# Projected biases and the low-rank product of an attention kernel: moved between engines and put in another order

## What was changed

- `bk` is appended as a column (with one of zeros) to `wk`, so that one product gives `e_row` and the constant `bq . bk` (258 columns for 256).
- `z`'s bias `wq^T bk` is no longer made by one-column matmuls. A transposed `wq` and `bk` spread over all partitions are loaded; GpSimd multiplies them, and ScalarE sums each half along its rows.
- The low-rank chain begins with the small product of `lora_down` and `lora_up`, during the warm-up transposes, then goes to `down_aux`; its last product (`delta`) stands ahead of `turn(2)`.
- `make_a(0)` stands ahead of `turn(0)`, `make_a(1)` ahead of `turn(1)`.
- `bq` is widened on ScalarE instead of VectorE. Loads are added and reordered, and statistics of the second sequence are placed later on VectorE. The warm-up is 18 transposes and 5 more instead of 24.

```diff
-        e_row = sb("e_row", [PT, D])[:, :]
-        b_parts = sb("b_parts", [PT, DT + 1])
-        z_bias = b_parts[:, 0:DT]
-        e_const = b_parts[:, DT:DT + 1]
+        e_parts = sb("e_parts", [PT, K_ROW])
+        e_row = e_parts[:, 0:D]
+        e_const = e_parts[:, D:D + 1]
+        z_bias = sb("z_bias", [PT, DT])
...
-        wk_sb, wq_sb, wv_t_sb, ffn_t_sb = (s[:, i, :].rearrange("p (t n) -> p t n", t=DT) for i in range(4))
+        wq_t_sb, wq_sb, wv_t_sb, ffn_t_sb = (s[:, i, :].rearrange("p (t n) -> p t n", t=DT) for i in range(4))
+        wk_sb = s[:, 4:6, :].rearrange("p t n -> p (t n)")[:, 0:DT * K_ROW].rearrange("p (t n) -> p t n", t=DT)
...
+        WARM, WARM_ON = 18, 5
...
             load_first(0)
-            sp.dma_start(wk_sb, rows(wk)).then_inc(wk_loaded, DMA)
+            sp.dma_start(wk_sb, rows(wk_bk)).then_inc(wk_loaded, DMA)
             load_first(1)
+            sp.dma_start(down_aux_sb, down_aux).then_inc(down_aux_loaded, DMA)
             sp.dma_start(wq_sb, rows(wq)).then_inc(wq_loaded, DMA)
             sp.dma_start(wv_t_sb, rows(wv_t)).then_inc(wv_loaded, DMA)
             load_first(2)
             load_first(3)
+            sp.dma_start(wq_t_sb, rows(wq_t)).then_inc(wq_t_loaded, DMA)
+            sp.dma_start(bk_all, row_for_all(bk)).then_inc(wq_t_loaded, DMA)
+            sp.dma_start(up_aux_t, up_aux_t_in).then_inc(up_aux_loaded, DMA)
             sp.dma_start(ffn_t_sb, rows(ffn_w_t)).then_inc(ffn_loaded, DMA)
-            sp.dma_start(down_aux_sb, down_aux).then_inc(lora_loaded, DMA)
-            sp.dma_start(up_aux_t, up_aux_t_in).then_inc(lora_loaded, DMA)
             sp.dma_start(bv_all, row_for_all(bv)).then_inc(bias_loaded, DMA)
             sp.dma_start(ffn_b_all, row_for_all(ffn_b)).then_inc(bias_loaded, DMA)
...
+            pool.wait_ge(wq_t_loaded, 2 * DMA)
+            nc.gpsimd.tensor_tensor(wq_t_sb, wq_t_sb, bk_all.unsqueeze(1).to_broadcast([PT, DT, D]), ALU.mult)\
+              .then_inc(wq_bk_made, 1)
             make_rstd(0, 2)
             make_first_prod(0, 2)
             make_first_prod(0, 3)
...
+            act.dma_start(bq_col[:, :], bq_in).then_inc(bq_loaded, DMA)
+            act.dma_start(lora[:, :], lora_in).then_inc(lora_loaded, DMA)
...
+            act.wait_ge(bq_loaded, DMA)
+            for o in range(DT):
+                nc.scalar.activation(bq_wide[:, o, :], bq_col[:, o:o + 1].to_broadcast([PT, PT]), ACT.Copy)\
+                  .then_inc(bq_spread, 1)
+            act.wait_ge(rank_mm, 1)
+            nc.scalar.activation(rank_t, o_ps[1][0:DDIM, 0:UDIM], ACT.Copy).then_inc(rank_made, 1)
             make_xn(0)
+            act.wait_ge(mid_rank_mm, 1)
+            nc.scalar.activation(mid_rank, o_ps[1][0:UDIM, D:2 * D], ACT.Copy).then_inc(mid_rank_made, 1)
             act.wait_ge(wv_loaded, DMA)
             nc.scalar.activation(vf_hi[:, :, 0:D], wv_t_sb, ACT.Copy).then_inc(wv_hi_made, 1)
+            make_xn(2)
             turned_hi(0)
-            make_xn(2)
             turned_hi(1)
             act.wait_ge(a_mm, 1)
             nc.scalar.activation(a_hi[:, :, :], two(s_ps[2][:, :]), ACT.Copy, scale=SCALE).then_inc(a_hi_made, 1)
             first_v_hi(0)
+            act.wait_ge(wq_bk_made, 1)
+            for d in range(DT):
+                nc.scalar.activation(wq_t_sb[:, d, :], wq_t_sb[:, d, :], ACT.Copy, scale=SCALE,
+                                     accum_out=z_bias[:, d:d + 1]).then_inc(z_bias_made, 1)
             first_v_hi(1)
-            act.wait_ge(low_rank_mm, 1)
-            nc.scalar.activation(low_rank, RANK_BANK[0:RANK, 0:D], ACT.Copy).then_inc(low_rank_made, 1)
             make_xn(4)
-            act.wait_ge(b_parts_made, 1)
+            act.wait_ge(z_bias_made, DT)
             first_z_hi(0)
             make_xn(6)
-            act.wait_ge(mid_rank_mm, 1)
-            nc.scalar.activation(mid_rank, RANK_BANK[0:UDIM, D:2 * D], ACT.Copy).then_inc(mid_rank_made, 1)
             first_z_hi(1)
...
-            dve.wait_ge(small_loaded, DMA)
-            for o in range(DT):
-                nc.vector.tensor_copy(bq_wide[:, o, :], bq_col[:, o:o + 1].to_broadcast([PT, PT]))\
-                  .then_inc(bq_spread, 1)
...
             dve.wait_ge(e_row_mm, 1)
-            nc.vector.tensor_scalar(e_row, s_ps[3][:, 0:D], SCALE, None, ALU.mult).then_inc(e_row_made, 1)
+            nc.vector.tensor_scalar(e_parts[:, :], s_ps[3][:, 0:K_ROW], SCALE, None, ALU.mult).then_inc(e_row_made, 1)
             make_first_xn(3)
             dve.wait_ge(wv_hi_made, 1)
             nc.vector.tensor_tensor(vf_lo[:, :, 0:D], wv_t_sb, vf_hi[:, :, 0:D].bitcast(f32), ALU.subtract)\
               .then_inc(wv_lo_made, 1)
             turned_lo(0)
-            dve.wait_ge(b_parts_mm, 1)
-            nc.vector.tensor_scalar(b_parts[:, :], o_ps[1][:, 0:DT + 1], SCALE, None, ALU.mult)\
-              .then_inc(b_parts_made, 1)
             dve.wait_ge(x0_loaded[2], DMA)
...
-            dve.wait_ge(x_loaded[1], DMA)
-            make_stats(1, range(0, 2))
             first_z_lo(1)
             turned_lo(2)
             turned_lo(3)
             dve.wait_ge(ffn_loaded, DMA)
             dve.wait_ge(delta_mm, 1)
             nc.vector.tensor_tensor(ffn_t_sb, two(o_ps[1][:, :]), ffn_t_sb, ALU.add).then_inc(ffn_summed, 1)
-            make_stats(1, range(2, TILES))
+            dve.wait_ge(x_loaded[1], DMA)
+            make_stats(1, range(0, 4))
             first_v_lo(2)
+            make_stats(1, range(4, TILES))
             make_mean_var(1)
...
-                    pe.wait_ge(mid_rank_made, 1)
+                    pe.wait_ge(e_row_made, 1)
...
+            def turn_identity(times):
+                for _ in range(times):
+                    nc.tensor.transpose(s_ps[2][:, 0:PT], identity[:, :], identity[:, :])
+
             pe.wait_ge(identity_made, 1)
-            for _ in range(WARM):
-                nc.tensor.transpose(s_ps[2][:, 0:PT], identity[:, :], identity[:, :])
-
+            turn_identity(WARM)
+            pe.wait_ge(lora_loaded, DMA)
+            nc.tensor.matmul(o_ps[1][0:DDIM, 0:UDIM], lora_down, lora_up_t, start=True, stop=True).then_inc(rank_mm, 1)
+            turn_identity(WARM_ON)
             pe.wait_ge(bq_spread, DT)
             pe.wait_ge(wk_loaded, DMA)
             for o in range(DT):
-                mm = nc.tensor.matmul(s_ps[3][:, 0:D], bq_wide[:, o, :], wk_sb[:, o, :],
+                mm = nc.tensor.matmul(s_ps[3][:, 0:K_ROW], bq_wide[:, o, :], wk_sb[:, o, :],
                                       start=(o == 0), stop=(o == DT - 1))
             mm.then_inc(e_row_mm, 1)
-            pe.wait_ge(small_loaded, DMA)
-            for o in range(DT):
-                nc.tensor.matmul(o_ps[1][:, DT:DT + 1], bq_wide[:, o, :], bk_col[:, o:o + 1],
-                                 start=(o == 0), stop=(o == DT - 1))
-            pe.wait_ge(wq_loaded, DMA)
-            for d in range(DT):
-                for o in range(DT):
-                    mm = nc.tensor.matmul(o_ps[1][:, d:d + 1], wq_sb[:, o, d * PT:(d + 1) * PT],
-                                          bk_col[:, o:o + 1], start=(o == 0), stop=(o == DT - 1))
-            mm.then_inc(b_parts_mm, 1)
-            turn(0)
+            pe.wait_ge(down_aux_loaded, DMA)
+            pe.wait_ge(rank_made, 1)
+            nc.tensor.matmul(o_ps[1][0:UDIM, D:2 * D], rank_t, down_aux_sb,
+                             start=True, stop=True).then_inc(mid_rank_mm, 1)
 
             def make_a(d):
                 for o in range(DT):
@@ -1279,27 +1289,23 @@
                                           start=(o == 0), stop=(o == DT - 1))
                 return mm
 
+            pe.wait_ge(wq_loaded, DMA)
             make_a(0)
+            turn(0)
+            make_a(1).then_inc(a_mm, 1)
             turn(1)
-            make_a(1).then_inc(a_mm, 1)
             first_v(0)
             first_v(1)
-            pe.wait_ge(lora_loaded, 2 * DMA)
-            pe.wait_ge(e_row_made, 1)
-            nc.tensor.matmul(RANK_BANK[0:RANK, 0:D], lora_down_t, down_aux_sb,
-                             start=True, stop=True).then_inc(low_rank_mm, 1)
             first_z(0)
-            pe.wait_ge(low_rank_made, 1)
-            nc.tensor.matmul(RANK_BANK[0:UDIM, D:2 * D], lora_up_t, low_rank,
-                             start=True, stop=True).then_inc(mid_rank_mm, 1)
             first_z(1)
-            turn(2)
-            turn(3)
-            pe.wait_ge(b_parts_made, 1)
+            pe.wait_ge(up_aux_loaded, DMA)
+            pe.wait_ge(mid_rank_made, 1)
             for d in range(DT):
                 mm = nc.tensor.matmul(o_ps[1][:, d * D:(d + 1) * D], mid_rank[:, d * PT:(d + 1) * PT], up_aux_t,
                                       start=True, stop=True)
             mm.then_inc(delta_mm, 1)
+            turn(2)
+            turn(3)
             scores(0, 0)
...
+        if name == "L0_attn_wk":
+
+            bk = _np.asarray(inputs["L0_attn_bk"]).reshape(-1, 1)
```

(59 more changed lines are left out.)

## The program it belongs to

```python
scale = x.shape[-1] ** (-0.5)
q = xn @ wq.T + bq
k = xn @ wk.T + bk
v = xn @ wv.T + bv
attn = softmax(einsum('bqd,bkd->bqk', q, k) * scale)
attention = einsum('bqk,bkd->bqd', attn, v)
lilora_weight = up_aux @ (lora_up @ (lora_down @ down_aux))   # (256x50) (50x4) (4x100) (100x256)
ffn = xn @ (W + lilora_weight).T + b
out = x + attention + ffn
```

## The kernel as it stood

| | us |
|---|---|
| median of 3 runs | 510.98 (510.89 to 511.2) |
| time of the profiled execution | 510.75 |
| its span in the profile | 508.9 |
| TensorE matmul busy | 503.8 (99%) |
| VectorE busy | 363.7 (71%) |
| GpSimd busy | 377.8 (74%) |
| ScalarE busy | 277.3 (54%) |

### Profiler output for the unedited kernel

One profiled execution on the slowest core, in us unless ns is written; L12 is line 12 of the kernel. 1 busy time (PEld: TensorE's weight loads), 2 busy tenths in 40 slices (PEclk: granted clock), 3 DMA queues, 4 the chain that ended last, 5 costly groups with the idle time before them and its releaser, 6 DMA issues.

```text
span 508.9 us, 8249 instructions
## 1 busy us (share of the span) xinstructions
PE 503.8 (99%) x3016; PEld 449.6 (88%) x3016; DVE 363.7 (71%) x825; ACT 277.3 (54%) x588; POOL 377.8 (74%) x228
## 2 busy tenths in 40 slices
PE   8999999999999999999999999999999999999997
PEld 7789988989889898998989889898998989899897
DVE  5779976958489585876768766696748748376594
ACT  3668873474736738266482657537474553724450
POOL 4768939886699966997869969799678976671730
PEclk9999999999999999999999999999999999999999
DMA  8120023000220005010050100501011010100102
GB/s 230 53 83 3 1 71 137 1 41 2 96 112 1 41 1 196 12 43 0 1 207 2 42 1 1 206 2 42 0 51 75 1 43 0 42 0 2 42 3 81
DMA packets 7681, 25.08 MB, mean 49 GB/s; under 512 B 836, under 2 KB 2778, under 8 KB 6746
## 3 DMA queue, kind: packets, MB, share of 16 engines
q1 hardware_dynamic: 7498, 24.54, 13.4%
q10 hardware_dynamic: 144, 0.03, 0.0%
HBM read 16.17 MB, written 8.39 MB: 48 GB/s over the span
## 4 chain that ended last, share of the span: by engine, by line
PE 97%; DMA 1%; DVE 0%; ACT 0%; POOL 0%; issue 0%; POOLq 0%
PE o_ps L1212 12%; PE o_ps L1211 12%; PE o_ps L1210 11%; PE g_ps L1082 10%; PE g_ps L1083 10%; PE g_ps L1084 10%; PE s_ps L1082 9%; PE s_ps L1083 9%; PE s_ps L1084 9%; DMA small<-in_small 1%; PE o_ps L1083 1%; PE o_ps L1084 1%; PE o_ps L1082 1%; PE g_ps L1154 0%; PE s_ps L1212 0%; PE s_ps L1211 0%
## 5 line engine op out<-in xcount | busy, mean ns | idle before, releaser
L532 POOL TENSOR_TENSOR p_lo<-s,p_hi 128x1024 fp32r<-128x1024 f32 x60 | 143.8, 2429 | 39.7 <-ACT p_hi L702 39.6
L695 ACT ACTIVATE s<-s,e 128x512 f32<-128x512 f32 x128 | 84.3, 713 | 117.4 <-DVE s L929 117.4
L1212 PE MATMUL o_ps<-v_lo,p_hi 128*128 128x256 f32 x480 | 136.1, 283 | 0.0
L1211 PE MATMUL o_ps<-v_hi,p_lo 128*128 128x258 f32 x480 | 135.1, 282 | 0.0
L1210 PE MATMUL o_ps<-v_hi,p_hi 128*128 128x258 f32 x480 | 134.6, 281 | 0.0
L1210 PEld LDWEIGHTS o_ps<-v_hi,p_hi 128*128 128x128 f32 x480 | 91.3, 190 | 1.7
L1211 PEld LDWEIGHTS o_ps<-v_hi,p_lo 128*128 128x128 f32 x480 | 91.1, 190 | 1.6
L1212 PEld LDWEIGHTS o_ps<-v_lo,p_hi 128*128 128x128 f32 x480 | 90.2, 188 | 0.0
L888 DVE SCALAR_TENSOR_TENSOR tile_max<-s_ps,e,tile_max 128x512 f32<-128x512 f32 x80 | 59.9, 749 | 34.2 <-PE s_ps L1084 32.6
L1082 PE MATMUL s_ps<-xt_hi,zt_hi 128*128 128x512 f32 x192 | 74.9, 390 | 0.0
L1083 PE MATMUL s_ps<-xt_lo,zt_hi 128*128 128x512 f32 x192 | 74.7, 389 | 0.0
(11 more groups left out here) (167 smaller groups left out, 1001.0 us busy)
## 6 DMA issues: line engine op xcount, KB each, us to landing
out<-base SPq DMA_DIRECT2D x15, 512.0 KB, 2.7
x_sb<-in_L_attn_x SPq DMA_DIRECT2D x7, 1024.0 KB, 8.1
x_t<-in_x_t SPq DMA_DIRECT2D x6, 1024.0 KB, 6.1
x_sb<-in_L_attn_x SPq DMA_DIRECT2D x4, 256.0 KB, 5.7
out<-base SPq DMA_DIRECT2D x4, 128.0 KB, 1.9
s<-in_L_attn_wk SPq DMA_DIRECT2D x1, 256.0 KB, 4.6
s<-in_L_attn_wq SPq DMA_DIRECT2D x1, 256.0 KB, 5.2
s<-in_L_attn_wv SPq DMA_DIRECT2D x1, 256.0 KB, 5.5
```

What stands on the lines that cost most here:

```text
L532: nc.gpsimd.tensor_tensor(p_pair(g, p_lo_sb, j), s_pair(j), p_pair(g, p_hi_sb, j).bitcast(f32), ALU.subtract).then_inc(p_lo_made, 1)
L695: nc.scalar.activation(s[:, n, :], s[:, n, :], ACT.Exp, bias=e[b % 2][:, n:n + 1]).then_inc(p_made, 1)
L1211: nc.tensor.matmul(o[:, 0:D + ONES], lo, v_hi[i][:, n, 0:D + ONES], start=False, stop=False)
L1212: mm = nc.tensor.matmul(o[:, 0:D], hi, v_lo[i][:, n, :], start=False, stop=last)
```

## A guess before measuring

TensorE, busy 99% of the span, was taken as the bound, so only the start of its unbroken stretch could move: 0.2 + 1.1 + 0.2 = 1.5 us, less 0.1, giving 509.6 us, between 508.9 and 510.9.

## On the chip

New time over old: 0.9963, so close to no change.

The changed kernel takes 508.97 us (median of 6 runs, 508.58 to 509.85) beside 511.08 us before (510.89 to 511.22): 2.1 us less, a ratio of 0.9963 with a 95% interval of 0.9953 to 0.9973. It is faster by more than 0.2%. The profiled execution took 509.78 us with a span of 507.9, so it is one of the slowest of the six; two of the six had a span of 507.9, the others 506.7 to 507.1. The six of the kernel before lay within 0.33 us (and of its 25 later runs 24 between 510.73 and 511.37, one at 511.81).

The account below looks back on a forecast made before the run.

Parts of the forecast that it names:

- The low-rank products behind the v product: On TensorE between v and z products: both low-rank products go, each holding up the next z product by about 0.56 us; 1.1 us.
- The last low-rank product moved ahead of two transposes: On TensorE ahead of the first score: moving this product fills a pause behind it; 0.2 us more.
- The front: TensorE before the first v product: one-column products mostly covered by the wait for the normalised tile; start 0.2 us earlier.
- Costs elsewhere: On GpSimd: one more 128x512 multiply, half of 2.85 us; z's bias at about 15 us, just ahead of first use at 16.
- the other outcome that the prediction weighed: Added loads (384 KB) and multiply delay bias and norm's third stage over 2 us; first score later, 511.8 us; slower, chance 0.08.
- The 0.1 us that the sum took off: At the first score: 0.1 us deducted since scores now wait for the low part of z, which VectorE makes last.

## Afterwards

### Why the prediction was right, and where its sum was off

The forecast was 509.6 us, 508.9 to 510.9, faster; measured were 508.97 us against 511.08. The direction and the place were right. The gain was taken at 1.4 us and came out at 2.1, so the time stands at the lower edge of the range.

**Main cause.** TensorE never waits behind its first score, and this score starts earlier, at 18.66 to 19.76 us in three profiles (two of the changed kernel, one of it with GpSimd's first multiply made to wait for a VectorE subtract) against 20.88 before. The larger part lies behind the first v product: from there to the first score 9.35 us became 7.77 to 7.80. With the two small low-rank products put back between the v and z products (and their ScalarE copies with them), the kernel with that wait took 509.99 us against 508.98, so moving them away is worth 1.0 us, half of the gain. With z's bias put back on TensorE, in a version freed of five warm-up transposes, it took 509.27 against 508.81 us: another 0.5 us, at the front. Its size is the less certain one: the ranges overlap (508.77 to 509.20 and 509.05 to 509.93), and with the five transposes left in it was 509.29 against 508.98 us, with two of five executions as fast as without the products.

**The rest** of 0.5 to 0.6 us was not tested by itself. The traces name parts of it. The first low-rank product made 256 columns and took 0.52 us to its successor; the small one put in its place, with 50 columns, took 0.30 when it stood at the same spot: 0.2 us. The first v product comes behind transposes instead of behind A, and the next one follows it after 0.22 or 0.23 us instead of 0.31: 0.1 us. And TensorE no longer waits 0.31 us for the second normalised tile ahead of its transposes, as ScalarE now starts that tile at 9.41 us instead of 9.72 and A stands ahead of them. The four one-column products of the constant `bq . bk` are gone too, and what they were worth is open.

**The low-rank products behind the v product, sized at 1.1 us: right in kind, too small.** The sum took for each the time from its start to the next z product (0.56 us). But the product ahead of it and the one behind it are followed late as well: the first matmul of a z product is followed after 0.34 us where it comes behind a low-rank product and after 0.22 to 0.24 where it comes behind another z product. With both put back, the small first one at 0.30 us and the second at 0.57 us to the next start, the stretch from first v to first score grew by 1.22 us and not by 0.87. For a product inserted between others, compare the stretch on both sides of it.

**The last low-rank product moved ahead of two transposes, sized at 0.2 us: this term failed.** From the second z product to the first score 3.52 us became 3.36. But in the kernel with the two small products put back, which keeps the move, it is 3.49. So the move itself gave 0.03 us: the two transposes and the last low-rank product take 1.90 us instead of 2.03, but the last z matmul is followed after 0.33 instead of 0.23. The other 0.13 us belongs to the low-rank product that no longer stands ahead of the second z product.

**The front, sized at 0.2 us: this step failed in its reason.** It held that the one-column products cost nothing as TensorE waits for the normalised tile anyway. These are the rows of the kernel before, and that of the changed kernel which answers to the second:

```profile
5.03 0.36 DVE L806 COPY base<-small 128x128 f32<-128x128 f32 x2 [5.03 <-DMA small<-in_small]
5.31 0.74 DVE L813 BATCH_NORM_STATS2 stats<-x_sb 128x6 f32<-128x256 f32 x2
...
8.53 0.66 PE L1096 MATMUL g_ps<-identity,x_t 128*128 128x128 f32 x4
...
10.36 0.66 PE L1096 MATMUL g_ps<-identity,x_t 128*128 128x128 f32 x4 [0.31 <-ACT x_t L604]
```

```profile
4.54 0.75 DVE L828 BATCH_NORM_STATS2 stats<-x_sb 128x6 f32<-128x256 f32 x2 [4.54 <-DMA x_sb<-in_L_attn_x]
```

The wait of 0.31 us stands at the second pair of tiles. At the first there was only a pause of 0.06 us, between the end of the one-column products (8.47 us) and the first transpose (8.53), with the tile complete at 8.48: two chains ended together, and the change shortened both. VectorE no longer widens `bq` ahead of its first statistics, so these start at 4.54 instead of 5.31 us, and ScalarE starts on the first normalised tile at 7.12 instead of 7.88 us. With the other chain shorter, TensorE's own front is the limit, and products put back there do cost: the 0.5 us above, where the step said zero. The two low-rank products that moved into the front take back little: with them put back behind it, the first v product started at 11.06 instead of 11.22 us, since TensorE then waited 1.00 us for the load of `wq` ahead of A. What the front gains as a whole differs from one execution to the next: the first v product, at 11.53 us before, starts at 10.88, 11.22 and 11.99 us in those three profiles. The middle one, of an execution of 509.0 us, is nearest to the median; there it is 0.3 us, near the 0.2 of the sum, by a balance that the step did not have.

**The range.** The profile shown for the changed kernel has the first v product 0.46 us later than before. In this execution two things went wrong that the prediction did not have. First, TensorE's identity transposes, 0.21 us apart at the start, pass to 0.11 us apart at another moment in every execution: at about 6.8 us in this one, before 5.8 us in the other. The front is now on the path, so this moves the end: the start of e_row differs by 0.60 us. Second, with the front late, GpSimd's first multiply starts 0.02 us ahead of VectorE's `vf_lo` subtract, and this takes 1.80 us instead of 0.68. When GpSimd's multiply was made to wait for the subtract it took 0.69 us. Median time was unchanged by that (508.98 against 508.99 us), so the race bears on the spread, not on the gain. The two profiles of the changed kernel are 1.10 us apart at the first score, which divides into 0.60 us by the first cause and 0.51 by the second; how often each happens stays open, and kernels with that wait in them still spread over 1.1 us and more.

**Costs elsewhere: right.** GpSimd's extra multiply takes 1.29 us and starts at 12.43 us, right behind the products; z's bias is complete at 15.11 us, and its first user, ScalarE's high part of z, starts at 16.65, right behind a normalised tile that ScalarE makes first. The multiply delays GpSimd's part of the third stage of the norm from 13.83 to 14.65 us, 0.8 us, and TensorE does not wait for it. So the other outcome that the prediction weighed, the bias and that stage over 2 us late and a time of 511.8 us, did not come about. The 0.1 us that the sum took off for scores that wait for the low part of z was not needed: that part is written at 19.43 us, the score starts at 19.76 behind a transpose. Such a wait is not far off: with five warm-up transposes fewer and GpSimd's first multiply made to wait, it was written at 18.74 us and the score started at 18.80, some 0.14 us later than the transposes allowed.

### What to carry to other kernels

When an engine is busy to the end without a wait, look for what sets the start of this stretch, and size a move by the starts of the neighbours on both sides. A wait of only 0.06 us doesn't say that the work ahead of it is free: two chains end together there, so shorten both in mind and see which is left. A run that undoes one move and keeps the next tells their shares apart: here a move that seemed worth 0.15 us by the stretch behind it was worth 0.03. And take a second profile when the executions of a kernel spread: the two here started their first score 1.10 us apart, half of the gain.

### What the runs showed of the hardware

- **VectorE and GpSimd block each other on SBUF operands.** The subtract with two inputs in SBUF took 0.68 us when it started 0.22 us ahead of a GpSimd multiply, and 1.80 us when it started 0.02 us behind one. The Trainium skill, page "SBUF — State Buffer", section "SBUF: two separate sides", says that the pair of ports shared by the two is an exclusive lock, held for the whole instruction by whoever starts first, also against a VectorE operation with two SBUF inputs. By that rule the subtract waits out the first of GpSimd's multiplies (1.26 us, half of the 2.52 that two took undisturbed) and then runs for 0.68, some 1.9 us in all; the trace has 1.80 and agrees. GpSimd loses in either order: 2.85 us for its two multiplies when VectorE was ahead, and 2.95 when the subtract ran between them, instead of 2.52.
- **TensorE's first transposes run at half the later rate, and the change comes at a moment that varies.** Five of them took 1.06, 0.91, 0.64 and 0.61 us from the first to the next product in four profiles, 0.21 us each in the first and 0.12 in the last. The granted clock in the profile is 1.00, the higher level of 2.4 GHz, all along (columns: stretch, busy us and count of TensorE, granted clock, DMA share, GB/s; changed kernel, first profile; two of the five in the first stretch are the low-rank product):

```profile
5.50:6.50 1.00, 1.00 (x5) 1.00 1.03 340
6.50:7.50 1.00, 1.00 (x8) 1.00 1.14 320
```

  The factor of two is that between 2.4 and 1.2 GHz, but only the starts show it, not the granted clock, so that it is the clock is not shown here. TensorE had been transposing from 1.53 us on in each of these profiles, and the change came between 4.7 us (the kernel before) and 7.0 us (z's bias on TensorE). The Trainium skill, page "TensorE: Matmul & The Clock Gate", section "What's actually happening", says that the clock is halved by default until activity releases it, and that the moment of the release varies by 500 ns to either side. The starts fit the first; the moment varied more here, over the 2.3 us from 4.7 to 7.0.
